# Local attention on one Trainium2 core: the scores of a head pair as two 64-row matmuls over three PSUM banks

### Which function is being tuned?

```python
DIM = 128; DEPTH = 2; HEADS = 8; DIM_HEAD = 64; WINDOW = 64
INNER = HEADS * DIM_HEAD
QK_SCALE = 8.0

def local_attention(q, k, v):
    b, h, n, d = q.shape
    w = n // WINDOW
    bq = q.reshape(b, h, w, WINDOW, d) * QK_SCALE
    ...
    bk, bv = (look_around(bk), look_around(bv))     # the window before and the own one
    ...
    sim = jnp.einsum('bhwid,bhwjd->bhwij', bq, bk)
    mask = (i < j) | (i > j + WINDOW) | (j == -1)
    sim = jnp.where(mask, -jnp.finfo(sim.dtype).max, sim)
    attn = jax.nn.softmax(sim, axis=-1)
    out = jnp.einsum('bhwij,bhwjd->bhwid', attn, bv)
    return out.reshape(b, h, n, d)

def _layer(x, wqkv, qs, ksc, wo, lg, lb, w1, b1, w2, b2):
    h = shift_token(x)
    q, k, v = jnp.split(h @ wqkv, 3, axis=-1)
    ...
    q = l2norm(q) * qs
    k = l2norm(k) * ksc
    q, k = rotary_xpos(q, k)
    o = local_attention(q, k, v)
    x = x + o @ wo
    ...                                             # gated feed-forward
    return x
```

### What was edited?

The keys are stored once, unpadded, by one copy of 128 partitions instead of two of 64. The scores of a pair are two matmuls over 64 rows each (rows 0 to 63 and 64 to 127 of the array), each into its own bank; the mask is written by two matmuls as well. The score banks are three, and unit `i` takes banks (0, 1), (0, 2) or (1, 2) in turn; the third bank comes from the turned weights, which have one bank instead of two. The waits follow: the scores of unit `i` wait for the first exponential of unit `i - 1` (before: both of unit `i - 2`), the weights of unit `i` are turned after the copy of unit `i - 1` (before: `i - 2`), and in every third unit the maxima wait for both exponentials of the unit before.

```diff
-        kT = [m.sb(f"kT{i}", [P, 2, NP, T]) for i in range(2)]
+        kT = [m.sb(f"kT{i}", [P, NP, T]) for i in range(2)]
...
-        s_ps = [m.ps(f"s{i}") for i in range(2)]
-        t_ps = [m.ps(f"t{i}") for i in range(2)]
+        s_all, t_ps = m.ps("s", (P, 3, 512)), m.ps("t")
         ft_ps = qk_ps[:, Q, :]
-        h_ps = s_ps + t_ps
+        h_ps = [s_all[:, i, :] for i in range(3)] + [t_ps]
...
-        CLEARED = 5
+        CLEARED = 3
...
+        def score_banks(i, nk):
+            first, last = ((0, 1), (0, 2), (1, 2))[i % 3]
+            return s_all[:, first:last + 1:last - first, 0:nk]
+
+        def head_order(i):
+            return (1, 0) if i % 3 == 1 else (0, 1)
...
                 for i in range(2):
-                    nc.gpsimd.memset(kT[i][:, :, :, :], 0.0).then_inc(cleared, 1)
                     nc.gpsimd.memset(pn[i][:, :, 0:HD], 0.0).then_inc(cleared, 1)
...
                     if j == 0:
                         pe.wait_ge(l.xT_sb[Q], NCH * b + c + 1)
-                        pe.wait_ge(l.xT_sb[K], 2 * (NCH * b + c + 1))
-                    at_least(pe, l.ex_rd, 2 * (i - 1))
+                        pe.wait_ge(l.xT_sb[K], NCH * b + c + 1)
+                    at_least(pe, l.ex_rd, 2 * i - 1)
                     k0 = 0 if c == 0 else P - HD
                     nk = P if c == 0 else 192
-                    both = s_ps[u % 2][:, 0:384].rearrange("p (h k) -> p h k", h=2)[:, :, 0:nk]
-                    pe.matmul(both, identb[:, :], mask[:, :, 192 - nk:], start=True, stop=False)
-                    pe.matmul(both, qT[p][:, j, c * P:(c + 1) * P], kT[p][:, :, j, k0:k0 + nk],
-                              start=False, stop=True).then_inc(l.s_mm, 1)
+                    both = score_banks(i, nk)
+                    for h in range(2):
+                        pe.matmul(both[:, h, :], identb[:, :], mask[:, 0, 192 - nk:], start=True, stop=False)
+                    for h in range(2):
+                        rows_ = slice(h * HD, (h + 1) * HD)
+                        last = pe.matmul(both[:, h, :], qT[p][rows_, j, c * P:(c + 1) * P], kT[p][rows_, j, k0:k0 + nk],
+                                         start=False, stop=True)
+                    last.then_inc(l.s_mm, 1)
...
                 def transpose_p(n, b, u):
...
                     pe.wait_ge(l.pn_rd, i + 1)
-                    at_least(pe, l.pT_sb, i - 1)
+                    at_least(pe, l.pT_sb, i)
                     for h in range(2):
-                        last = pe.transpose(t_ps[u % 2][:, h * P:(h + 1) * P], pn[u % 2][:, h, P:2 * P], ident[:, :])
+                        last = pe.transpose(t_ps[:, h * P:(h + 1) * P], pn[u % 2][:, h, P:2 * P], ident[:, :])
...
                 def k_copy(n, b, c):
...
-                    for h in range(2):
-                        rows_ = slice(h * HD, (h + 1) * HD)
-                        nc.scalar.copy(kT[b % 2][rows_, h, :, c * P:(c + 1) * P],
-                                       qk_ps[rows_, K, :].rearrange("p (j t) -> p j t", j=NP)).then_inc(l.xT_sb[K], 1)
+                    nc.scalar.copy(kT[b % 2][:, :, c * P:(c + 1) * P],
+                                   qk_ps[:, K, :].rearrange("p (j t) -> p j t", j=NP)).then_inc(l.xT_sb[K], 1)
...
                 def exps(n, b, u):
...
-                    for h in range(2):
+                    both = score_banks(i, nk)
+                    for h in head_order(i):
                         head = 2 * j + h
-                        nc.scalar.activation(pe_[u % 2][:, h, 0:nk], s_ps[u % 2][:, h * 192:h * 192 + nk], ACT.Exp,
+                        nc.scalar.activation(pe_[u % 2][:, h, 0:nk], both[:, h, :], ACT.Exp,
...
                 def maxima(n, b, u):
...
-                    src = s_ps[u % 2][:, 0:384].rearrange("p (h k) -> p h k", h=2)[:, :, 0:nk]
+                    src = score_banks(i, nk)
+                    if i % 3 == 1:
+                        dve.wait_ge(l.ex_rd, 2 * i)
                     at_least(dve, l.nb_rd, i)
                     dve.tensor_reduce(top[:, :], src, AX.X, ALU.max, negate=True).then_inc(l.top_s, 1)
```

More of the change, by code:

```diff
@@ L2534, in project @@
                         pe.wait_ge(l.hT_sb, 2 * (b + 1))
-                    at_least(pe, l.xT_sb[x], (x + 1) * i)
+                    at_least(pe, l.xT_sb[x], i)
                     pe.matmul(qk_ps[:, x, :], hT[:, c * P:(c + 1) * P], t.wqkv[n][:, x * INNER:(x + 1) * INNER],
@@ L2579, in transpose_p @@
                     pe.wait_ge(l.pn_rd, i + 1)
-                    at_least(pe, l.pT_sb, i - 1)
+                    at_least(pe, l.pT_sb, i)
                     for h in range(2):
-                        last = pe.transpose(t_ps[u % 2][:, h * P:(h + 1) * P], pn[u % 2][:, h, P:2 * P], ident[:, :])
+                        last = pe.transpose(t_ps[:, h * P:(h + 1) * P], pn[u % 2][:, h, P:2 * P], ident[:, :])
                     if c == 1:
                         for h in range(2):
-                            last = pe.transpose(t_ps[u % 2][:, (2 + h) * P:(3 + h) * P], pn[u % 2][:, h, 0:P], ident[:, :])
+                            last = pe.transpose(t_ps[:, (2 + h) * P:(3 + h) * P], pn[u % 2][:, h, 0:P], ident[:, :])
                     last.then_inc(l.pT_mm, 1)
@@ L2809, in p_copy @@
                     k = 2 * (c + 1)
-                    nc.scalar.copy(pT[u % 2][:, 0:k, :], t_ps[u % 2][:, 0:k * P].rearrange("p (h t) -> p h t", h=k)).then_inc(l.pT_sb, 1)
+                    nc.scalar.copy(pT[u % 2][:, 0:k, :], t_ps[:, 0:k * P].rearrange("p (h t) -> p h t", h=k)).then_inc(l.pT_sb, 1)
                 def o_copy(n, b, c):
```

### What does the profiler show before the change?

The page is one execution under the profiler, slowest core; times in us unless marked ns, Lnnn a source line. Parts: engine busy times, 40 slices in busy tenths (PEclk is TensorE's granted clock), DMA queues, the critical chain, the costliest instruction groups (busy, mean ns, idle before and its releaser), DMA issues. The chain is left out here.

```text
span 2412.8 us, 39039 instructions
## 1 busy us (share of the span) xinstructions
PE 1957.8 (81%) x12704; PEld 1067.4 (44%) x12704; DVE 1865.4 (77%) x4483; ACT 1324.2 (55%) x2838; POOL 691.2 (29%) x600
## 2 busy tenths in 40 slices
PE   5778787786488999876952758999998999999985
PEld 2233333332234444443421425665655556666553
DVE  5999999999557777741226788888886788888865
ACT  5675666754124444433433007787875488878731
POOL 1333343423201222222441133333331233333211
PEclk8999898988779999988986879999999999999998
DMA  8000000000021111103334140000000000000010
GB/s 283 4 1 5 5 5 5 0 5 5 25 84 36 39 41 39 41 23 101 104 94 142 47 124 1 8 3 1 1 1 18 10 6 6 1 1 1 2 35 27
DMA packets 92826, 83.24 MB, mean 35 GB/s; under 512 B 26628, under 2 KB 77104, under 8 KB 91633
## 3 DMA queue, kind: packets, MB, share of 16 engines
q1 hardware_dynamic: 88528, 72.69, 10.4%
q0 software_dynamic: 4096, 8.06, 1.0%
HBM read 39.06 MB, written 37.85 MB: 32 GB/s over the span
## 5 line engine op out<-in xcount | busy, mean ns | idle before, releaser
L762 DVE TENSOR_TENSOR_SCAN m_hs<-m_da,m_bu 128x1024 f32<-128x1024 f32 x128 | 303.2, 2408 | 0.3
L459 PE MATMUL m_ps_y_ps<-m_prod,m_ident 128*128 128x512 f32 x512 | 278.5, 672 | 4.9 <-DVE m_prod L772 4.9
L1318 ACT ACTIVATE a_pt<-a_ps_s 128x1024 f32<-128x1024 f32 x128 | 131.1, 1025 | 227.0 <-PE a_ps_s L1096 227.0
L369 POOL TENSOR_TENSOR m_bu<-m_dtu,m_bsb 128x1024 f32<-128x1024 f32 x64 | 151.4, 2366 | 360.4 <-ACT m_bsb L610 233.1
L2800 ACT ACTIVATE l_pe<-l_ps_s,l_nbias,l_qs 128x192 f32<-128x192 f32 (+1 forms) x512 | 244.7, 487 | 13.6 <-DVE l_nbias L2956 11.6
L1435 DVE TENSOR_REDUCE a_mpad<-a_ps_s 128x4 f32<-128x1024 f32 x128 | 156.8, 1225 | 91.8 <-PE a_ps_s L1088 90.7
L1088 PE MATMUL a_ps_s<-a_heads 32*128 32x256 f32 x1024 | 186.7, 444 | 44.5 <-DVE a_mpad L1435 29.7
L1096 PE MATMUL a_ps_s<-a_qm,a_heads 32*128 32x256 f32 x1024 | 184.8, 437 | 1.6 <-ACT a_pt L1318 1.2
L2572 PE MATMUL l_ps_s<-l_kT,l_qT 128*128 128x384 f32 (+1 forms) x512 | 179.9, 433 | 0.0
L619 ACT ACTIVATE m_da<-m_dt,m_a_neg 128x510 f32<-128x510 f32 x256 | 167.8, 714 | 2.8 <-DVE m_hs L762 1.5
L2810 ACT COPY l_pT<-l_ps_t 128x256 f32<-128x256 f32 (+1 forms) x256 | 122.9, 480 | 72.0 <-PE l_ps_t L2582 45.6
(11 more groups left out here) (325 smaller groups left out, 4662.4 us busy)
## 6 DMA issues: line engine op xcount, KB each, us to landing
slots<-m_void SPq DMA_DIRECT2D x16, 516.0 KB, 6.1
e_xs<-slots SPq DMA_DIRECT2D x16, 258.0 KB, 2.8
ys<-m_void SPq DMA_DIRECT2D x8, 512.0 KB, 6.6
qk<-a_qk SPq DMA_DIRECT2D x16, 256.0 KB, 2.0
a_heads<-qk SPq DMA_DIRECT2D x64, 64.0 KB
ew_w<-in_w SPq DMA_DIRECT2D x2, 2048.0 KB
e_yy<-ys SPq DMA_DIRECT2D x16, 256.0 KB, 5.0
m_xt<-in_L_attn_x SPq DMA_DIRECT2D x8, 256.0 KB, 3.1
```

The costliest lines, as they stand in the source:

```text
L369: nc.gpsimd.tensor_tensor(bu[s % 4][:, :, :], dtu[p][:, :, :], b2, ALU.mult).then_inc(bu_rd, 1)
L459: last = pe.matmul(y_ps[h][:, :], ident[:, :], prod[s % 2][:, h, :], start=False, stop=(s == NS - 1))
L762: dve.tensor_tensor_scan(hs[s % 2][:, :, :].rearrange("p h t -> p (h t)"), da[s % 4][:, :, :, :].rearrange("p h q t -> p (h q t)"), bu[s % ...
```

### How long did it take before?

| | |
|---|---|
| time, median of 3 runs | 2420.82 us (2417.42 to 2421.51) |
| profiled execution, own time | 2414.76 us |
| its span | 2412.8 us, mean granted TensorE clock 0.920 |
| busy over the span | PE 1957.8 us (81%), weight loads 1067.4 us, DVE 1865.4 us (77%), ACT 1324.2 us (55%), GpSimd (POOL) 691.2 us (29%) |
| first and last score matmul (line 2572) | 1456.3 us and 2291.3 us |
| first and last matmul of the feed-forward (line 2679) | 1837.3 us and 2383.7 us |

### What happened to the run time?

New time over old: 1.0207, so slower.

The changed kernel takes 2468.42 us (median of 8 runs) against 2418.4 us before (8 runs): ratio 1.0207, 95% interval 1.0191 to 1.0222, so 2.1% or 50 us slower. The forecast had been 2413 us.

A forecast was written before the change was run, and what follows sets the result against it. PE was taken to set the pace, busy 209.9 of 220 us, with DVE 7% behind. From 2420.8 us, 40 us saved on PE and 32 us given back in waits made 2413 us, range 2388 to 2440.

The forecast's parts named there:

- the closer wait: Scores wait for the previous first exponential: 0.3 to 0.5 us in two or three of eight units, 32 us lost.
- the saving on TensorE: In the score matmuls: overlap of the two heads, less the added mask matmuls, saves 25 to 50 us, 40 taken.
- The rate that the prediction used: For the split score matmuls: eight records of 32 rows and 256 columns start 0.10 us each, a full one costs 0.21.
- The 0.05 us for the second mask: At the mask: two mask matmuls with two weight loads give back about 0.05 us in a unit.
- The saving on ScalarE: At the copy of the keys: ACT saves one copy of 0.58 us in 64, 37 us, mostly off the path.
- The forecast to the other side: Loop scores, maxima, exponential, scores closes in nearly every unit: PE waits 58 us, kernel takes 2439 us; slower: chance 0.35.

### Why was the prediction wrong?

The main cause of the 50 us is the closer wait: the scores of a unit now wait for the first exponential of the unit before, instead of for those of two units before. Put into the kernel before by itself, with nothing else changed, it took the kernel from 2415.95 to 2450.58 us, 35.5 of the 45.3 us that the attention grew by, and 0.99 of the 1.40 us by which the period of a sequence grew. The prediction had this step, and its size: it expected PE to wait 0.3 to 0.5 us in two or three units of each sequence, about 1 us in each of 32 sequences, 32 us. The period grew by 0.99 us with this wait alone, 32 us in 32 sequences. The sum fits better than its parts. PE waits in three of eight units, as expected, but 1.34 us in one of them, and 2.1 us in a sequence; 1.1 us of other idle time of PE went away against it.

The mechanism of that step: PE is not the only pace-setter. The chain runs from the maxima over the bias and the first exponential to the next scores. While two banks decoupled it, PE could start a unit's mask up to 1.57 us ahead of that exponential's end and its scores up to 1.40 us (medians, in the seventh unit of a sequence), and behind such scores it stood idle 0.77 us for DVE. Now it starts the mask 0.15 us behind that end, then does scores, transposes, weighing and a projection, and DVE waits for the projection: 66.8 us in all after the change, 28.7 us before. That the scores must come early was shown from the other side: with the weights turned and weighed ahead of the scores, PE no longer waited at the mask and the kernel took 2583.88 us.

The step that failed is the saving on TensorE. The prediction took 40 us off (25 to 50), because the heads' matmuls would overlap half to fully and two masks would give back 0.05 us. The heads do overlap, their records start 6 to 7 ns apart. Yet PE's work in the attention grew by 20 us, from 705.5 to 725.8 us. From the mask to the first transpose a unit takes PE 0.628 instead of 0.543 us at 128 keys and 0.785 instead of 0.808 us at 192, and from the first transpose to the second 0.165 instead of 0.109 us in each. The term was mis-sized from minus 40 to plus 20. On the time of the attention 9.8 us of these 20 show beyond the effect of the closer wait, since PE waits about 10 us less at the mask when it is busy longer. Two comparisons show where the error lies:

- The 64-row form has a price for each entry and exit. Read from the starts of the records, and so inferred, it is 0.096 us of gap ahead of the first pair of matmuls, 0.107 us for that pair's weight load, which nothing covers, 0.095 us behind the second pair, and 0.056 us for the first load of the transposes. That is 0.35 us in a unit, and overlap gives 0.21 us at 128 keys and 0.32 us at 192. The rate that the prediction used came from four matmuls at once of 256 columns, where a pass is 0.213 us and stands for four; from the first to the second pass it is 0.320 us there, so the same uncovered 0.107 us was in the trace of before. It weighs less beside a long pass that stands for four matmuls than beside a short one that stands for two.
- The 0.05 us for the second mask was not the fault. With mask and scores both split in two but over full rows, so that the form never changes, PE took 0.07 us more at 128 keys and 0.04 us at 192 (0.612 and 0.854 us from mask to transpose, against 0.543 and 0.817), and at the same waits the attention went from 783.6 to 791.9 us. The transposes stayed 0.109 us apart there.

The gaps on the way into and out of the 64-row form agree with the Trainium skill, TensorEngine Tiling (Array Packing), section "Key Properties": changing the tiling mode drains the engine. Here that is 0.096 and 0.095 us.

TensorE: Matmul & The Clock Gate of the Trainium skill, section "The mechanism", says in one place that weight loads overlap matmuls in flight only where the row groups differ, and in another that a load into the background weight buffer is pulled ahead too. The trace bears out the wider statement alone: before, a load over all rows started 2 ns behind the matmul ahead of it with no gap between the passes, and after, the second load of the 64-row form is covered as well. The measurement decides.

The saving on ScalarE was sized about right (37 us forecast, 33 us measured) and rightly put off the path: with it and with the 64-row matmuls the attention took 793.0 us, without both 791.9 us. The wait for the one bank of turned weights and the wait of the maxima, which the prediction left out, cost nothing that shows, 0.4 us of attention.

The forecast to the other side was nearer but not right either: it had PE waiting 0.3 us in six of eight units, 58 us, and 2439 us as the time. PE waited 65 us before the mask, in three of eight units for the most part. That the two totals are near each other is luck: the waits were half as many and longer, and 37 us of old waits went away against them. And since nothing was saved against it, the kernel took 2468 us. The error of sign came from setting a sure-looking saving against the wait, with a rate from another shape: had the 40 us been left off, the same sum would have given 2453 us, a loss.

### What carries over to other kernels?

When a change takes away a bank's depth, look in the timeline of before for units that run ahead of the release the new wait will ask for: their lead, less the idle time that follows, is about the price (here 2.1 us of new waits in a sequence less 1.1 us of old ones, for 0.99 us), and it comes back on the engine that waits for the work behind. Price packed matmuls (several at once in different rows of the array) by the same shape, and add to each group of them the way in, the first load, the way out and the first load behind it, 0.35 us here; two passes of 128 columns in each of two row halves save only 0.21 us. A wait at the head of a queue isn't always worth filling with other work: where what waits feeds the loop, moving it back costs more, 115 us here.

### What did the runs show of the hardware that was not expected?

- Two fp32 matmuls of 64 rows stream together, but the form costs gaps: 0.096 us in, 0.107 for the first load, 0.095 out, and 0.056 for the first load behind it. With the first three the time from mask to transpose adds up: 0.067 + 0.053 + 0.096 + 0.107 + 2 x 0.107 + 0.095 = 0.632 us at 128 keys, measured 0.638 in the unit shown, and 0.082 + 0.080 + 0.096 + 0.107 + 2 x 0.160 + 0.095 = 0.780 us at 192, measured 0.784.
- The weighing of the values, two matmuls into the two 64-column halves, has the same pattern: of its pairs of 128 columns the second starts 160 ns behind the first (107 and 53, for a load of 64 columns), the following ones 109 and 110 ns behind each other, their loads covered.
- The price of the way back was in the trace of before, too: where full-row transposes follow the weighing, at 1604.273 us, the first stands 204 ns behind the last pair of the weighing, the second 164 ns behind the first, and the next ones 109 ns apart.
